# Q's squares, cosine product and rope sum on GpSimd from head 34 on, and Q's norm weight folded into its rope tables

## The edit

From head 34 on (`by_pool`) ScalarE no longer squares Q: it evicts the raw tile alone, and GpSimd squares the evicted bf16 tile, multiplies it with the cosine table and later adds the cosine and sine products. The matmul that sums the squares comes behind piece 3 instead of piece 2 for these heads. For all heads the norm weight leaves the eviction (now a copy) and is multiplied into Q's four pairs of rope tables by GpSimd, one instruction of 128x1024 for each, and 1/sqrt(128) goes into the bias of the exponential that makes the factor.

```diff
-qnwS = EC(nc.sbuf_tensor("qnwS", [128, 2], F32))
+qnwS = EC(nc.sbuf_tensor("qnwS", [128, 1], F32))
+    def by_pool(n):
+        return n >= 34
# VectorE
-        e.tensor_scalar(qnwS[:, 1:2], qnwS[:, 0:1], INV_SQRT_D, None, ALU.mult).then_inc(s_qw, 1)
@@ cosine_q(n)
             if n % 16 == 0:
-                e.wait_ge(s_tab[i % 2], 32 * (i // 2 + 1))
+                e.wait_ge(s_qtb, i - 3)
@@ sine_q(n)
+            if n % 16 == 0:
+                e.wait_ge(s_qtb, n // 16 + 1)
@@ finish_q(n)
-            e.wait_ge(s_qt2, n + 1)
-            e.wait_ge(s_qt1, n + 1)
-            e.wait_ge(s_dmm, n + 1)
-            e.tensor_tensor(qsum, qt1, qt2, ALU.add).then_inc(s_qsm, 1)
+            if not by_pool(n):
+                e.wait_ge(s_qt2, n + 1)
+                e.wait_ge(s_qt1, n + 1)
+                e.wait_ge(s_dmm, n + 1)
+                e.tensor_tensor(qsum, qt1, qt2, ALU.add).then_inc(s_qsm, 1)
             e.wait_ge(s_qsm, n + 1)
             e.wait_ge(s_qrs, n + 1)
             e.tensor_tensor(ar[:, qo:qo + 512], qsum, qrs, ALU.mult).then_inc(s_qT, 1)
@@ the loop over units, behind piece 3
-                    if pr == 0 and n + 2 < NN:
-                        cosine_q(n + 2)
# ScalarE
@@ square_q(n)
-            e.activation(qsq, ps[6], AF.Square).then_inc(s_qsq, 1)
-            if n == 0:
-                e.wait_ge(s_qw, 1)
-            e.activation(qraw, ps[6], AF.Identity, scale=qnwS[:, 1:2]).then_inc(s_qraw, 1)
+            if not by_pool(n):
+                e.activation(qsq, ps[6], AF.Square).then_inc(s_qsq, 1)
+            e.activation(qraw, ps[6], AF.Copy).then_inc(s_qraw, 1)
@@ rms_q(n)
-            e.activation(qrs, qln, AF.Exp, scale=cstS[:, C_NEGH:C_NEGH + 1]).then_inc(s_qrs, 1)
+            e.activation(qrs, qln, AF.Exp, bias=cstS[:, C_LOGD:C_LOGD + 1],
+                         scale=cstS[:, C_NEGH:C_NEGH + 1]).then_inc(s_qrs, 1)
# TensorE
-                if n + 2 < NN and (pr, k) == (0, half):
+                if n + 2 < NN and (pr, k) == (0, 3 if by_pool(n + 2) else half):
                     sum_q(n + 2)
# GpSimd
+        def weigh_tables(i):
+            to = tab_at(i)
+            e.wait_ge(s_tab[i % 2], 32 * (i // 2 + 1))
+            if i in (5, 6):
+                e.wait_ge(s_zm, 2 * (i - 4))
+            e.tensor_scalar(ar[:, to:to + 1024], ar[:, to:to + 1024], qnwS[:, 0:1], None,
+                            ALU.mult).then_inc(s_qtb, 1)
+        def square_and_cosine_q(n):
+            i = 4 + n // 16
+            e.wait_ge(s_qraw, n + 1)
+            e.tensor_tensor(qsq, qraw, qraw, ALU.mult).then_inc(s_qsq, 1)
+            if n % 16 == 0:
+                e.wait_ge(s_qtb, i - 3)
+            e.wait_ge(s_qsm, n)
+            e.tensor_tensor(qt1, qraw, ar[:, tab_at(i):tab_at(i) + 512], ALU.mult).then_inc(s_qt1, 1)
+        def add_q(n):
+            e.wait_ge(s_qt2, n + 1)
+            e.wait_ge(s_qt1, n + 1)
+            e.wait_ge(s_dmm, n + 1)
+            e.tensor_tensor(qsum, qt1, qt2, ALU.add).then_inc(s_qsm, 1)
@@ ahead of attention
+        e.wait_ge(s_const, 160)
+        weigh_tables(4)
@@ clear_pairs(n)
+            e.wait_ge(s_qtb, 2 if n else 1)
@@ the loop over heads n
             if n in (18, 34):
                 e.wait_ge(s_qT, n - 2)
                 tables(6 + n // 34)
+            if n in (0, 19, 35):
+                weigh_tables({0: 5, 19: 6, 35: 7}[n])
+            if by_pool(n + 2) and n + 2 < NN:
+                square_and_cosine_q(n + 2)
             if n < 12:
                 load(k)
                 k += 1
...
             if n >= 32:
                 piece_factors(2 * n)
+            if by_pool(n + 2) and n + 2 < NN:
+                add_q(n + 2)
             if o_of(n) is not None:
                 load(k)
                 k += 1
# host
-    cst[:, 5] = 0.5
+    cst[:, 5] = -0.5 * np.log(128.0)
```

More of the change, by code:

```diff
@@ L26 @@
 NY = 3
-INV_SQRT_D = float(1.0 / np.sqrt(np.float32(128.0)))
-C_NEGC, C_EPSLN, C_EPSRMS, C_INV_E, C_INV_D, C_HALF, C_ZERO, C_ONE, C_NEGH, C_NEG1 = range(10)
+C_NEGC, C_EPSLN, C_EPSRMS, C_INV_E, C_INV_D, C_LOGD, C_ZERO, C_ONE, C_NEGH, C_NEG1 = range(10)
 def o_of(n):
@@ L203, in build @@
     s_gs = sem("gshalf_done")
-    s_qw = sem("q_weight_scaled")
+    s_qtb = sem("q_tables_weighted")
     s_kr = sem("kr_group_matmuls_done")
@@ L865, in scalar_program @@
         e.dma_start(cstS[:, :], d_cst[:, :]).then_inc(s_cst, 16)
-        for dst, csrc in ((qnwS[:, 0:1], d_qnw), (knwS, d_knw), (gsS[:, 0:4], d_gs), (hmS, d_hm), (b0S, d_b0), (b1S, d_b1),
+        for dst, csrc in ((qnwS, d_qnw), (knwS, d_knw), (gsS[:, 0:4], d_gs), (hmS, d_hm), (b0S, d_b0), (b1S, d_b1),
                           (identS, d_ident), (identhS, d_identh), (onesmS, d_onesm), (maskS, d_mask)):
```

## The program it belongs to

```python
xn = _layernorm(x)                                   # x: (8, 2048, 2048)
q = (xn @ Wq.T).reshape(B, S, 16, 128).transpose(0, 2, 1, 3)
k = (xn @ Wk.T).reshape(B, S, 4, 128).transpose(0, 2, 1, 3)
v = (xn @ Wv.T).reshape(B, S, 4, 128).transpose(0, 2, 1, 3)
q = q * lax.rsqrt(mean(q * q, -1) + 1e-6) * q_norm_w  # RMS norm, then k likewise
k = k * lax.rsqrt(mean(k * k, -1) + 1e-6) * k_norm_w
q = q * cos + rotate_half(q) * sin                    # rope, then k likewise
k = k * cos + rotate_half(k) * sin
# bias: per-head Rq @ Rk.T of rank 32 in 12 of the 16 heads (4 of them symmetrised)
scores = (q @ k.T) / sqrt(128) + bias                 # causal
attn = softmax(scores) @ v
out = x + attn @ Wo.T + ffn(xn)                       # ffn: 2048 -> 8192 -> 2048, gelu
```

## Baseline

| | |
|---|---|
| time, median of 3 runs | 2890.11 us (2883.05 to 3364.85) |
| the profiled execution | 2891.91 us, span of its slowest core 2890.4 us |
| spans of the 8 cores | 2870.5 to 2890.4 us |
| PE busy, whole span | 2737.1 us (95%) |
| DVE busy | 1966.1 us (68%) |
| ACT busy | 1157.2 us (40%) |
| POOL busy | 682.9 us (24%) |
| 900 to 1000 us: PE, DVE, ACT, POOL busy | 91.18, 77.89, 82.46, 22.24 us |
| 1000 to 1100 us: PE, DVE, ACT, POOL busy | 93.72, 72.89, 80.77, 28.52 us |
| granted TensorE clock, 400 to 1100 us | 1.00 |
| granted TensorE clock, 1100 to 1200 us | 0.97 |

### Profiler output for the unedited kernel

One profiled execution on the slowest core, in us unless ns is written; L12 is line 12 of the kernel. 1 busy time (PEld: TensorE's weight loads), 2 busy tenths in 40 slices (PEclk: granted clock), 3 DMA queues, 4 the chain that ended last, 5 costly groups with the idle time before them and its releaser, 6 DMA issues.

```text
span 2890.4 us, 48918 instructions; the slowest of 8 cores (2870.5 to 2890.4 us)
## 1 busy us (share of the span) xinstructions
PE 2737.1 (95%) x15152; PEld 1366.5 (47%) x15152; DVE 1966.1 (68%) x3402; ACT 1157.2 (40%) x2090; POOL 682.9 (24%) x966
## 2 busy tenths in 40 slices
PE   5999989999998999889999999999999999999999
PEld 2444445555555555534444444444444444444444
DVE  5644556677787777717767677676877776677776
ACT  4546678887788888712102112022021021120220
POOL 1001112123322222223430220311334302203112
PEclk9999999999999999999999999999999999999999
DMA  9452335543442233398944444547999544444467
GB/s 199 125 122 51 68 55 95 90 84 69 69 76 50 50 57 56 60 159 158 174 90 87 83 91 82 92 87 150 166 175 178 93 88 86 87 84 90 87 106 156
DMA packets 96585, 290.66 MB, mean 101 GB/s; under 512 B 13136, under 2 KB 24400, under 8 KB 93776
## 3 DMA queue, kind: packets, MB, share of 16 engines
q0 software_dynamic: 62688, 219.18, 44.1%
q1 hardware_dynamic: 32064, 68.17, 9.3%
q10 hardware_dynamic: 1584, 0.18, 0.0%
HBM read 467.85 MB, written 29.36 MB: 172 GB/s over the span
## 4 chain that ended last, share of the span: by engine, by line
PE 80%; ACT 5%; DMA 5%; DVE 4%; issue 4%; POOL 0%; ACTq 0%; DVEq 0%; SPq 0%; POOLq 0%
PE sc L1271 24%; PE ps L1271 24%; PE ps L1139 8%; PE ps L1166 4%; PE sc L1100 4%; PE ps L1227 3%; PE sc L1189 3%; PE ps L1210 3%; PE sc L1196 2%; DMA ex<-y1sp 2%; PE sc L1166 2%; PE sc L1125 1%; DVE statS L725 1%; DMA xnT<-w 1%; ACT ar L1013 1%
## 5 line engine op out<-in xcount | busy, mean ns | idle before, releaser
L1271 PE MATMUL sc<-ar,xnT 128*128 128x512 f16 (+1 forms) x2560 | 572.9, 383 | 13.2 <-DVE ar L797 5.3
L1271 PE MATMUL ps<-ar,xnT 128*128 128x512 f16 (+1 forms) x2560 | 563.3, 379 | 1.9 <-DVE tmp L810 1.4
L725 DVE TENSOR_REDUCE statS<-sc 128x1 f32<-128x1024 f32 (+7 forms) x384 | 350.0, 912 | 247.7 <-PE sc L1196 190.3
L786 DVE TENSOR_TENSOR xnT<-xnT 128x1024 bf16<-128x1024 bf16 x640 | 471.1, 737 | 69.3 <-DMA xnT<-w 58.8
L1271 PEld LDWEIGHTS sc<-ar,xnT 128*128 128x128 bf16 x2560 | 251.5, 99 | 324.5 <-issue 30.0
L1271 PEld LDWEIGHTS ps<-ar,xnT 128*128 128x128 bf16 x2560 | 250.2, 98 | 304.7 <-issue 3.3
L1364 POOL DMA_DIRECT2D xnT<-w x256 | 139.1, 546 | 590.9 <-PE sc L1271 310.3
L1189 PE MATMUL sc<-ar 128*128 128x512 bf16 (+3 forms) x640 | 213.0, 349 | 45.2 <-ACT ar L1013 37.2
L1139 PE MATMUL ps<-xnT,ar 128*128 128x512 f16 x1024 | 242.4, 386 | 10.1 <-ACT tmp L960 10.1
L1271 PE MATMUL ps<-xnT 128*128 128x512 f16 x1024 | 227.9, 381 | 5.3 <-ACT tmp L1049 5.3
L1271 PE MATMUL sc<-xnT 128*128 128x512 f16 x1024 | 226.2, 379 | 3.7 <-ACT tmp L1049 3.7
(11 more groups left out here) (127 smaller groups left out, 3693.5 us busy)
## 6 DMA issues: line engine op xcount, KB each, us to landing
xnT<-w POOLq DMA_DIRECT2D x256, 512.0 KB, 7.0
ar<-wq POOLq DMA_DIRECT2D x64, 512.0 KB, 5.4
ar<-wo POOLq DMA_DIRECT2D x64, 512.0 KB, 5.5
ar<-x SPq DMA_DIRECT2D x16, 1024.0 KB, 8.4
ar<-xT SPq DMA_DIRECT2D x48, 256.0 KB, 9.8
outT<-ar SPq DMA_DIRECT2D x48, 256.0 KB, 8.1
y1sp<-tmp POOLq DMA_DIRECT2D x64, 128.0 KB, 5.6
ex<-y1sp SPq DMA_DIRECT2D x64, 128.0 KB, 10.6
```

Of the source, the lines that this page charges most:

```text
L725: e.tensor_reduce(stat(u, 2 * r + (a > 0)), scb[pc % 2][:, 0:b - a], axis=AX.X, op=ALU.max, negate=True).then_inc(s_max, 1)
L786: e.tensor_tensor(wsum(i), wblk(U, x), wblk(U, y), op).then_inc(s_ws, 1)
L1271: mm = e.matmul(corner(U, bank), left[:, k * 128:(k + 1) * 128], x, start=(k == 0 and not adds), stop=(k == 7), skip_group_check=adds)
```

## Forecast, written ahead of the run

TensorE sets the pace, losing time mostly to late exponentials; 0.3 to 0.4 us saved a head gives about 10 us over 30 heads, with GpSimd's passes nearly free. Forecast 2880 us, between 2867 and 2895 us.

## Timing with the edit

The kernel now needs 0.56% more time.

The changed kernel took 2914.88 us (median of 22 runs, all of them counted), the kernel before 2896.54 us (22 runs beside it). Both medians hold runs in which the cores of one die, or of both, had a lower granted clock (0.82 to 0.93 instead of 0.99 in those of the changed kernel), so every ratio here is taken from the runs without that. It is 1.0056, 95% interval 1.0031 to 1.0080: the change made the kernel slower by about 16 us, within the 2% band. The profiled execution took 2899.0 us, and its slowest core has a span of 2897.1 us.

What follows compares the result with a forecast made beforehand.

Steps and rivals of the forecast that it cites:

- the loop of scores, row maximum and exponential: From about 620 to 1160 us, TensorE, busy 91 to 94%, loses about 0.9 us a head waiting for ScalarE's exponential.
- The gain: Lighter ScalarE and VectorE shorten TensorE's waits by 0.3 to 0.4 us a head, about 10 us over 30 heads.
- TensorE's wait of 0.45 us for the exponential: In the head shown, square and eviction stand ahead of that exponential; without the square the 0.45 us wait goes.
- GpSimd's price: GpSimd, busy under 30%, has room for three 128x512 passes of 1.57 us, about 4.7 us a head.
- some 0.4 us to spare: Square ends near 1010.4 us, its sum comes near 1010.8 us; where GpSimd is late, TensorE stalls tenths of a microsecond.
- the sentence on the other side: GpSimd's passes near 2.5 us, or slowing VectorE: square holds TensorE 1 us in 30 heads, about 2910 us; no chance given.

## Afterwards

### Why the prediction was wrong

**The main cause.** The kernel got slower, by about 16 us, because GpSimd's new passes stop VectorE's `tensor_scalar` instructions, which scale the bf16 probability rows, until the pass has ended. The stretch from the logarithm of Q's RMS factor of head 34 to that of head 63 took 554.9 us before and 570.5 us after. With the matmul that sums the squares reading a constant tile, cutting the three passes from 512 to 64 columns took 23.3 us off it (570.7 to 547.4 us). Adding such passes, with no use of their results, to the kernel before added 33.4 us (31.6 us on the cores whose granted clock stayed at 1.00). In that stretch the scaling instructions beside a pass took 43.0 us more than undisturbed in the changed kernel and 2.4 us more before. So the change took 32 us of work from VectorE in these 29 heads and gave it 41 us of standing still, ahead of row maxima that ScalarE and TensorE wait for.

**What bounds the stage.** The prediction said that TensorE is busy for over 90% there and loses about 0.9 us a head in the loop of scores, row maximum and exponential. That held (22.5 us in 29 heads, 0.8 us a head), and it is why the change could hurt: a longer step of VectorE in that loop shows on TensorE, though only in part, as 41 us of standing still against 32 us of work made the stretch 15.7 us longer. It shows not only ahead of the scores. In the changed kernel the output projection waited 10.5 us for ScalarE's logarithm, from 3.0 us.

**The gain.** About 10 us was forecast from the lighter ScalarE and VectorE. With GpSimd's passes cut short, the stretch was 7.5 us below the kernel before, of which the later sum of squares alone gives 1.1 us. The size was near, but by luck, for the path was another. The prediction said that without the square TensorE's wait of 0.45 us for the exponential would go. With the passes cut short it is still there at the same place of a late head:

```profile
992.68 0.38 PE L1193 MATMUL sc<-ar 128*128 128x512 bf16 x1 [0.45 <-ACT ar L1016]
```

Over the whole stretch the waits for the exponential came to 26.7 us with short passes and 22.5 us before. Nor did ScalarE's work on Q hold the exponential up in the earlier head looked at: the exponential behind it began 1.66 us after that work did, with two operations there as with one, because it waited for the row maximum (0.48 us before, 1.06 us after). What shrank was TensorE's wait ahead of Q's projection, for ScalarE's eviction of the output projection: 1.7 us with short passes, 8.0 us before, and still 8.3 us with the square alone on GpSimd, so it goes with the cosine product and rope sum taken from VectorE. The gain came from heads 49 to 63 (288.7 against 296.5 us); heads 34 to 49 gained nothing (258.7 against 258.4 us).

**GpSimd's price, the step that failed.** The prediction counted a pass at 1.57 us, asked whether GpSimd had room and whether the square came in time, and found room and some 0.4 us to spare. There was room, and the passes took only 1.04 to 1.20 us. The square was late all the same between heads 34 and 49, where TensorE stood 7.9 us ahead of the sum of squares; but that cost nothing, for with the matmul reading a constant tile, so that it waited for no square, the stretch stayed at 570.7 us. What was left at zero was the effect on VectorE, 41 us of standing still. It stood in the sentence on the other side ("or slow VectorE down"), priced through a late square and not through VectorE, and got no weight in the forecast. That the 2910 us named there lie near the measured time is luck: the stall that they are made of cost nothing. The trace of the kernel before had a row for the effect. In the timeline of that kernel, beside GpSimd's masking of the bias rows:

```profile
742.26 1.66 POOL L1434 TENSOR_SCALAR ar<-ar,hmS 128x512 bf16<-128x512 bf16 x1
743.11 0.34 DVE L699 TENSOR_SCALAR xnT<-xnT,statS 128x512 bf16<-128x512 bf16 x1
743.37 0.79 DVE L700 TENSOR_SCALAR xnT<-xnT,statS 128x896 bf16<-128x896 bf16 x1
```

A scaling of 896 columns took 0.79 us beside the pass, and 0.45 us where none ran; it ended 0.24 us after the pass. The mean of the line, 0.47 us over all its shapes between heads 34 and 49, hid it. Its maximum of 0.80 us didn't, as even 1024 columns take 0.48 us undisturbed.

The scaling of 512 columns ahead of it shows something else. It began 0.85 us into the pass, took its usual 0.34 us and ended 0.46 us before the pass did. All 64 scalings of that size beside such a pass, on the eight cores between heads 34 and 63, took 0.34 to 0.35 us. So GpSimd's masking, a `tensor_scalar`, let a scaling through on its way, and took 1.66 us instead of 1.57 us then. The new passes, all `tensor_tensor`, did not: each scaling that began within one ended 0.15 to 0.29 us after it. Why the two differ stays open.

**What a pass collides with is a matter of place.** The square runs mostly while VectorE makes a row maximum, which isn't slowed: with the square alone on GpSimd the scaling instructions took 7.2 us more than undisturbed, and the stretch was 555.2 us. The cosine pass falls on the scaling of 1024 columns (1.31 us on average instead of 0.48 us) and the rope sum on one of 512 columns (1.13 us instead of 0.34 us); with these two back on VectorE the stretch was 15.3 us shorter.

**Who holds whom.** The scalings that began 0.1 to 0.2 us behind one of the new passes ended just after it, and the row maximum over 1024 columns took 1.22 us without a pass and 1.23 us beside one. The Trainium skill, "SBUF — State Buffer", section "Who interferes with whom", states that GpSimd's SBUF ports are VectorE's second pair, that `tensor_scalar` in its two-port modes contends for them, that whoever issues first keeps the pair for the whole instruction while the other "fully blocks", and that `tensor_reduce` never contends on this chip. The traces agree for the new passes and for the row maximum. For GpSimd's masking pass they differ, as a scaling ran in the midst of it at full speed (0.34 us), and there the measurement decides.

**The rest.** Putting the sum of squares a slot later cost nothing (553.8 us alone). The norm weight in the tables cost 1.8 us between heads 0 and 16 and nothing from head 34 on. Which piece of it does that wasn't tried; the exponential of the RMS factor takes 0.81 us with its bias and 0.72 us without, which would be 1.4 us for 16 heads if all of it showed. Why the passes cost some 32 us in the kernel before and 23.3 us in the changed one also stays open; VectorE's scaling took 48.5 and 43.3 us more than undisturbed there.

### What to carry to other kernels

Before moving elementwise work from VectorE to GpSimd, look in the timeline at what VectorE does during GpSimd's present passes, and compare maxima of one shape with its median. If VectorE's bf16 `tensor_scalar` instructions would fall beside the new passes, price each collision with a `tensor_tensor` pass as the rest of the pass, in VectorE's time, and compare that with the work removed: here 41 us against 32 us. A pass is cheap beside row maxima from PSUM, so its place in VectorE's order counts for more than how busy GpSimd is.

### What the runs showed of the hardware that was not expected

- A GpSimd pass of 1.20 us stretched a `tensor_scalar` over 128x1024 bf16 of VectorE from 0.48 us to 1.37 us, and one of 1.15 us stretched a 128x512 from 0.34 us to 1.18 us, although the engines share no data there. `tensor_reduce` from PSUM was not stretched. GpSimd's masking pass (`tensor_scalar` over 128x512) let a scaling of 512 columns through at 0.34 us and held the next one to its end (0.79 us instead of 0.45 us).
- On GpSimd, `tensor_tensor` over 128x512 took 1.04 us with the same bf16 tile as both inputs, and 1.15 us with two tiles or with f32 output. The pass with two tiles took 1.20 to 1.33 us where a scaling of VectorE, held by the pass before, was still running when it began. All are shorter than its `tensor_scalar` of one bf16 tile (1.57 us). Over 64 columns a pass took 0.3 us.
- TensorE's wait ahead of one matmul can vanish (7.9 us) and come back whole ahead of others (from 7.0 to 17.1 us) without a change in time.
